# The list of columns is made before the last two of eight embedding parts, and ScalarE does those parts' roots and copies behind all its sums

## The edit

In the streams of ScalarE, VectorE and TensorE the parts 6 and 7 (counted from 0) of the embedding are split off. VectorE and TensorE make the list behind part 5 and then do parts 6 and 7; ScalarE does the roots and then the copies of these parts behind its last sum. The arithmetic is the same.

```diff
+EARLY_PARTS = 6
...
         for n in range(len(PIECES)):
-            if n < PARTS:
+            if n < EARLY_PARTS:
                 copy_h(act, n)
-                if 1 <= n < PARTS - 1:
+                if 1 <= n < EARLY_PARTS - 1:
                     root(act, n + 1)
             sizes(act, n)
+        for part in range(EARLY_PARTS, PARTS):
+            root(act, part)
+        for part in range(EARLY_PARTS, PARTS):
+            copy_h(act, part)
...
-        for part in range(PARTS):
+        for part in range(EARLY_PARTS):
             embed(part)
-            if part + 2 < PARTS:
+            if part + 2 < EARLY_PARTS:
                 norm(part + 2)
         listed()
+        for part in range(EARLY_PARTS, PARTS):
+            norm(part)
+        for part in range(EARLY_PARTS, PARTS):
+            embed(part)
         for g in range(len(GROUPS)):
             for t in tiles(g):
                 turn(t)
...
         for part in range(PARTS):
+            if part == EARLY_PARTS:
+                list_columns(pe)
             turn_h(pe, part)
...
             embed_h(pe, part)
-        list_columns(pe)
```

## What the kernel has to compute

```python
h = jnp.maximum(_layernorm(x, axis=-1), 0.0)                 # x: 5120 x 64
# first network, adj: 5120 x 5120, sparse; u are the first 2048 rows, i the others
u = par_u[0] * par_u[1] * (diag_u[:, None] * h_u @ W_u) + h_u
i = par_i[0] * par_i[1] * (diag_i[:, None] * h_i @ W_i) + h_i
e = jnp.concatenate([u, i], axis=0)                          # the embedding
g = adj @ (adj.T @ e)
x = x + (g - mean(g)) * rsqrt(var(g) + LN_EPS) * ln_gamma + ln_beta + h
# second network: two layers that keep only edges whose softmax is over a threshold
h = jnp.maximum(_layernorm(x, axis=-1), 0.0)
x = x + second_network(h, adj)
```

## Where the time went without the edit

| | before |
|---|---|
| time, median of 3 runs | 199.4 us |
| the profiled execution, its own time | 198.82 us |
| its span on the slowest core (core 5) | 197.1 us |
| spans of the eight cores | 194.0 to 197.1 us |
| PE busy | 104.1 us (53%) |
| DVE busy | 111.6 us (57%) |
| ACT busy | 43.6 us (22%) |
| POOL busy | 44.5 us (23%) |

### Its profile

How to read it: one execution, slowest core, us unless ns; L and a number is a source line. 1 busy time by engine, 2 the same in 40 slices (tenths; PEclk the granted TensorE clock), 3 DMA queues, 4 the chain that set the end, 5 groups by cost and what they waited for, 6 DMA issues and landing times.

```text
span 197.1 us, 2918 instructions; the slowest of 8 cores (194.0 to 197.1 us)
## 1 busy us (share of the span) xinstructions
PE 104.1 (53%) x1137; PEld 84.1 (43%) x1137; DVE 111.6 (57%) x201; ACT 43.6 (22%) x124; POOL 44.5 (23%) x72
## 2 busy tenths in 40 slices
PE   0003857766672310006961983896498299689600
PEld 0002735555551200005851763684376177588500
DVE  0078888888826703668519808646763955551420
ACT  0032787777792000000010010001001000110300
POOL 6500000000000057778000003700730470000220
PEclk9999999999999999999997599589669958999955
DMA  5999999996000029999999400996599240000000
GB/s 137 290 301 330 325 346 319 342 320 255 0 0 0 0 45 255 300 318 313 328 346 325 173 0 2 277 291 231 167 277 320 57 156 0 3 0 3 3 33 10
DMA packets 6786, 35.47 MB, mean 180 GB/s; under 512 B 1356, under 2 KB 1484, under 8 KB 5744
## 3 DMA queue, kind: packets, MB, share of 16 engines
q0 software_dynamic: 5184, 20.51, 33.1%
q1 hardware_dynamic: 1440, 14.57, 22.8%
q10 hardware_dynamic: 144, 0.16, 0.2%
HBM read 38.16 MB, written 0.16 MB: 194 GB/s over the span
## 4 chain that ended last, share of the span: by engine, by line
PE 36%; DVE 30%; issue 8%; ACT 8%; DMA 6%; POOL 2%; POOLq 0%; DVEq 0%; ACTq 0%
PE ps L1969 28%; DVE own_turned L1851 9%; DMA own_raw<-column_quarters,own_index 6%; PE ps L1979 5%; ACT own_columns_in L1728 3%; ACT own_wide L1736 3%; DVE own_squares L1779 2%; DVE own_centred L1778 2%; DVE own_var L1780 2%; DVE own_mean L1776 2%; DVE own_h L1795 2%; DVE own_centred L1786 2%; DVE own_emb L1797 1%; PE ps L1941 1%; PE ps L1987 1%
## 5 line engine op out<-in xcount | busy, mean ns | idle before, releaser
L1969 PE MATMUL ps<-own_turned,own_emb 128*64 128x192 f32 (+2 forms) x560 | 54.4, 366 | 38.6 <-DVE own_turned L1851 38.4
L1851 DVE STREAM_TRANSPOSE own_turned<-own_raw 128x1280 f32<-128x1280 f32 x36 | 52.9, 1495 | 23.0 <-DMA own_raw<-column_quarters,own_index 22.0
L1969 PEld LDWEIGHTS ps<-own_turned,own_emb 128*64 128x64 f32 x560 | 43.5, 166 | 49.1 <-issue 21.9
L1697 POOL DMA_INDIRECT own_raw<-column_quarters,own_index x36 | 35.9, 997 | 115.3 <-DVE own_index L1842 60.1
L1736 ACT ACTIVATE own_wide<-ps 128x768 f32<-128x768 f32 (+2 forms) x7 | 5.0, 719 | 116.7 <-PE ps L1969 116.7
L1728 ACT ACTIVATE own_columns_in<-own_columns_in 128x640 f32<-128x640 f32 x40 | 28.8, 722 | 0.0
L1941 PE MATMUL ps<-own_x_and_small,own_h_t 64*128 64x64 f32 x80 | 19.1, 422 | 10.8 <-ACT own_h_t L1722 10.8
L1941 PEld LDWEIGHTS ps<-own_x_and_small,own_h_t 64*128 64x128 f32 x80 | 17.6, 326 | 14.4 <-ACT own_h_t L1722 10.9
L1932 PE MATMUL ps<-own_ident,own_emb 128*64 128x128 f32 x40 | 10.2, 419 | 19.3 <-DVE own_emb L1788 19.3
L1865 DVE TENSOR_TENSOR own_edge<-ps,own_valid 128x384 f32<-128x384 f32 (+2 forms) x7 | 3.5, 500 | 28.0 <-PE ps L1979 28.0
L1932 PEld LDWEIGHTS ps<-own_ident,own_emb 128*64 128x64 f32 x40 | 5.7, 162 | 21.4 <-issue 15.0
(11 more groups left out here) (74 smaller groups left out, 62.4 us busy)
## 6 DMA issues: line engine op xcount, KB each, us to landing
own_columns_in<-own_columns SPq DMA_DIRECT2D x7, 1600.0 KB, 26.4
own_x_and_small<-x_and_small SPq DMA_DIRECT2D x1, 1430.0 KB, 9.1
own_columns_in<-own_columns SPq DMA_DIRECT2D x1, 960.0 KB, 42.1
own_columns_in<-own_columns SPq DMA_DIRECT2D x1, 640.0 KB, 42.6
own_raw<-column_quarters,own_index POOLq DMA_INDIRECT x36, 10.2
own_out<-own_rest ACTq DMA_DIRECT2D x1, 160.0 KB, 1.9
```

The costliest lines, as they stand in the source:

```text
L1697: nc.gpsimd.indirect_dma_start(out=o.raw[:, t % RAW, :], out_offset=None, in_=o.table, in_offset=bass.IndirectOffsetOnAxis(ap=o.index[:, t ...
L1851: nc.vector.transpose(o.turned[g % 2][:, :, cols], o.raw[:, t % RAW, :].rearrange("p (k a) -> p k a", a=WIDE))\
L1969: done = nc.tensor.matmul(k.bank(EDGE_BANKS[g % 2], n * WIDE, rows=half(b)), o.emb[:, b, :], o.turned[g % 2][:, b, 0:n * WIDE], start=b < ...
```

## Forecast, written ahead of the run

VectorE was taken as the limit before the first matmuls: list to 66.4 us, norms to 75.5, last embed to 80.8, six turns to 89.9 instead of 90.5; so 199.4 - 0.6 = 198.8 us, range 197.8 to 199.8 us.

## Timing with the edit

Slower: a run takes 4.7% more time than it did.

The changed kernel took 208.91 us (median of 4, 207.12 to 209.52) and the kernel before 199.42 us (median of 4): a ratio of 1.0466 with a 95% interval of 1.04 to 1.0532, so it is slower by 4 to 5%. It was forecast 0.3% faster.

What follows compares the result with a forecast made beforehand.

Steps and rivals of the forecast that it cites:

- The list and the gathers come 3.6 us sooner: Parts 6 and 7 moved behind ScalarE's sums: VectorE ends the list at 66.4 us instead of 70.0.
- The terms named for it: ScalarE's stops before its sums end: two roots, each 1.00 us idle and 0.21 us work, and two copies of 0.73 us.
- VectorE gives most of it back: After the list VectorE does two norms of 4.5 us each, to 75.5 us, then part 7's embed, before the turns.
- the last embed: VectorE's embed of part 7, forecast to start at 79.8 us and end at 80.8 us, before the six turns.
- The six turns: VectorE's turns of six gathered tiles before the first matmuls: 1.51 us each, 80.8 + 9.1 = 89.9 us, before 90.5.
- Everything behind hangs on that chain, so the end moves by 0.6 us: Matmuls, fold and turns follow the first group's matmuls, which start 0.6 us sooner: 199.4 - 0.6 = 198.8 us.
- Part 7's way from norm to product: After the second norm, ending at 75.5 us: 4.9 us before, taken as 4.3, so the last embed starts at 79.8.
- a rival: VectorE slower beside gathers, or part 7 at 4.9 us and more: one microsecond more gives 199.8 us; slower by over 0.3%: 0.13.

## Afterwards

### Why the prediction was wrong

**The list and the gathers come 3.6 us sooner: right.** On an undelayed core the list ended at 65.3 us instead of 70.0; 1.0 us of that was an earlier load of the input, and 3.7 us are left. (The terms named for it, two roots of 1.21 us and two copies of 0.73 us, add to 3.9 us.)

**VectorE gives most of it back: right, though the time of the last embed was met by luck.** It was forecast at 79.8 us and began at 79.9, because two differences of about 1.1 us cancel, the earlier load of the input and a longer way of part 7: the second norm ended at 74.4 us (75.5 forecast), but part 7 then took 5.5 us to its product and not 4.3, because ScalarE does both roots ahead of both copies. Its copy of part 6 waited until 72.5 us for part 7's root, and TensorE came to part 7 only at 75.6 us. Of the tiles, three and not four would have landed by the forecast 80.8 us (the fourth turn before waited until 84.74 us, less 3.6 us is 81.1), which changes nothing. The six turns took 8.5 us and not 9.1 (1.41 us each back to back). The first matmuls started at 89.5 us, forecast near 90.

**Everything behind hangs on that chain, so the end moves by 0.6 us: not contradicted where nothing else came in, but not shown closely.** Six cores ended at 193.9 to 195.6 us (mean 195.0), the eight before at 194.0 to 197.1 (mean 195.6). The difference is 0.6 us, but the load of the input alone moves the first sum by up to 1.6 us from core to core. Against a forecast of 198.8 us the changed kernel with at most four gathers open took 197.79 us, 1.1% under the kernel before; why it gained more than 0.6 us was not traced.

**The step that failed: "Part 7's way from norm to product took 4.9 us ... I take 4.3, so that the last embed starts at 79.8".** A duration was read where the DMA engines and GpSimd were idle, and laid into a stretch in which GpSimd issues gathers. On two cores of one die that way took 17.0 us (74.4 to 91.4) and 12.6 us (74.4 to 87.0) instead of 5.5. The six turns and all that follows waited for it, and the slowest core's span was 207.3 us. The prediction named the right place as a rival, that VectorE's operations run slower beside the gathers or that part 7 takes 4.9 us and more, but priced it at one microsecond. VectorE's operations were not slower (norm 4.5 us in both places). TensorE's were late, by up to 9.7 us at one signal.

**The main cause of the measured time** is that the change puts TensorE's work for the last part, on which every later step waits, about 10 us behind the first gather, where GpSimd has issued some five gathers more than have moved. There TensorE stalls on some cores: its last signal for that part came 9.7 and 5.6 us after its work should have ended, and these two cores set the time. Shown by removing it: with GpSimd held to four open gathers the changed kernel takes 197.79 us (eight executions, on another chip) instead of 208.91. Shown by moving the work: with only one part behind the list, TensorE is through with it within 8 us of the first gather, and the kernel takes 197.51 us, where on the same chip the changed kernel took 207.69 us. Shown without the change: 16 small exchanges between TensorE and ScalarE added to the kernel before in the same stretch took 0.99 us each at first and then, on two cores, up to 6.6 us, and the kernel took 210.22 us; with four open gathers they stayed at 0.99 us, and it took 199.37 us (one execution each, on different chips). The lead is the condition that this one wait takes away; it isn't enough by itself, since other cores had the same lead and no stall. The kernel before has the stall too, but there TensorE's work hardly meets it: on one core two matmuls of the first group started 1.48 us apart instead of 0.1 us.

**What stays open.** By what path a lead of GpSimd's gathers holds TensorE up was not shown, nor why it struck two or so cores of one die while others with the same lead ran free. The changed kernel without the wait was not run on the chip on which the four-gather limit was tried, so a part of that difference may belong to the chip. One observation goes with it: on all four cores of the die with the delays the trace lacks records of the gathers' landing signals (328 of 576 there on core 3 of the changed kernel, 262 and 270 on the two late cores with the exchanges), while the other die has all 576. The kernel before has such a die too (418 of 576 on core 5). Every trace taken has one, all stalls found lie on it and none on the other die, and with four open gathers it lacks far fewer (at least 532 of 576 are there). So the recording itself may be a part of the cause, or the missing records another effect of the same congestion. Whether an execution of which no records are taken would have the delay can't be told from these runs, as all of them are of recorded executions.

### What to carry to other kernels

Before work is moved into idle time, look at what else runs there: a gap in which an engine has nothing to do may be hiding a stall, as TensorE's 21 us ahead of the first group mostly did. Where GpSimd issues gathers faster (1.26 us) than the DMA engines move them (2.1 us), a wait on the gather four places back is worth a try: here it cost little bandwidth (295 GB/s beside 303), and no signal of TensorE was late with it. When the slowest core is the metric, read the view of the cores first: six of eight ended about where the forecast had them, and the time was set by the two that didn't.

### What the runs showed of the hardware

- While GpSimd's gathers were four to eight ahead of their data, TensorE on some cores started single matmuls up to 1.48 us apart (0.1 us undisturbed) and gave a signal up to 9.7 us late, at a granted clock of 1.00 and with its inputs ready. With the added exchanges, TensorE started 0.05 us behind ScalarE's copy in the same stretch.
- Dense DMA traffic alone didn't do it: with four gathers open, the DMA engines were 99% busy at 295 GB/s from 76 to 92 us (core 5), and no signal was late on any of the eight cores.
- The cores struck were 1 and 3 in the changed kernel's first four executions; in a later series they were 5 and 7 for the same kernel, and 4 and 5 for the kernel before with the exchanges.
